# Two GELU feed-forward layers: tokens prepared two groups ahead, and the next attention's preparation a group earlier

**Trace summary.** The page is one execution under the profiler, slowest core; times in us unless marked ns, Lnnn a source line. Parts: engine busy times, 40 slices in busy tenths (PEclk is TensorE's granted clock), DMA queues, the critical chain, the costliest instruction groups (busy, mean ns, idle before and its releaser), DMA issues. The chain is left out here.

```text
span 1166.7 us, 35875 instructions
## 1 busy us (share of the span) xinstructions
PE 880.3 (75%) x14275; PEld 673.0 (58%) x14340; DVE 833.5 (71%) x2256; ACT 712.0 (61%) x1487; POOL 568.6 (49%) x600
## 2 busy tenths in 40 slices
PE   3677668879999665678888579998739966777776
PEld 2455557746777544356665346775538843555675
DVE  4677756878878697678886577766747667787565
ACT  4686556666555665576648466657537765865554
POOL 3464835556657355164352422122453547658475
PEclk9799768888999976799999789989859996985689
DMA  5145133241111100100001000000023231112120
GB/s 134 54 127 68 56 99 115 58 84 38 30 29 29 33 23 19 44 32 13 4 4 47 1 2 4 4 4 2 13 85 117 76 77 32 37 30 72 45 73 20
DMA packets 63584, 53.48 MB, mean 46 GB/s; under 512 B 14480, under 2 KB 51859, under 8 KB 63293
## 3 DMA queue, kind: packets, MB, share of 16 engines
q1 hardware_dynamic: 57196, 41.95, 13.7%
q0 software_dynamic: 4544, 8.43, 2.4%
q10 hardware_dynamic: 1683, 0.81, 0.3%
HBM read 34.53 MB, written 17.24 MB: 44 GB/s over the span
## 5 line engine op out<-in xcount | busy, mean ns | idle before, releaser
L1461 ACT ACTIVATE area<-psum 128x512 bf16<-128x512 f32 (+2 forms) x164 | 85.8, 538 | 126.0 <-PE psum L786 68.2
L2087 DVE TENSOR_TENSOR area<-psum,area 128x512 bf16<-128x512 f32 (+3 forms) x156 | 92.9, 619 | 40.6 <-ACT area L1461 39.2
L2750 DVE TENSOR_TENSOR area<-area 128x512 bf16<-128x512 f32 x106 | 76.1, 722 | 45.7 <-ACT area L1973 31.7
L1645 ACT ACTIVATE area<-psum 77x1024 f32<-77x1024 f32 (+1 forms) x96 | 92.8, 1017 | 20.9 <-PE psum L939 13.2
L1370 PE MATMUL psum<-xT_hi,moe 128*128 128x128 bf16 x848 | 100.3, 230 | 3.7 <-DVE xT_lo L2087 1.9
L2867 POOL TENSOR_TENSOR moe<-stage,moe 128x512 bf16<-128x512 f32 x47 | 54.2, 1157 | 81.7 <-ACT moe L1456 81.6
L2995 POOL TENSOR_TENSOR area<-area 128x640 bf16<-128x640 f32 x64 | 79.6, 1264 | 14.9 <-ACT area L1804 14.9
L1388 PE MATMUL psum<-moe,area 128*128 x424 | 85.9, 283 | 0.7 <-DVE area L2750 0.6
L1370 PE MATMUL psum<-xT_lo,moe 128*128 128x128 bf16 x424 | 86.1, 230 | 0.0
L2860 POOL TENSOR_SCALAR rstd<-moments 128x4 f32<-128x4 f32 (+1 forms) x49 | 13.5, 275 | 144.8 <-DVE moments L2072 144.3
L1370 PEld LDWEIGHTS psum<-xT_hi,moe 128*128 x848 | 77.7, 104 | 8.6 <-issue 5.5
(11 more groups left out here) (287 smaller groups left out, 3063.8 us busy)
## 6 DMA issues: line engine op xcount, KB each, us to landing
stage<-in_w_L0m SPq DMA_DIRECT2D x16, 256.0 KB, 2.9
area<-sorted_in SPq DMA_DIRECT2D x16, 256.0 KB, 3.8
sorted_out<-area SPq DMA_DIRECT2D x16, 256.0 KB, 2.5
stage<-in_w_L2m SPq DMA_DIRECT2D x16, 256.0 KB, 2.7
stage<-in_w_L3m SPq DMA_DIRECT2D x16, 256.0 KB, 2.8
sorted_in<-area SPq DMA_DIRECT2D x2, 1472.0 KB, 7.8
stage<-in_w_L2a SPq DMA_DIRECT2D x8, 320.0 KB, 3.3
wide_rows<-area SPq DMA_DIRECT2D x2, 960.0 KB, 10.9
```

Of the source, the lines that this page charges most:

```text
L1461: ins = act.activation(out, bank, ACT.Copy)
L1645: act.activation(A.PF[n % 4][0:A.L, :].rearrange("p (k n) -> p k n", k=2), K.ST[0:A.L, 2 * half:2 * half + 2, :], ACT.Exp, scale=A.scale). ...
L2087: ins = dve.tensor_tensor(out, bank, high, ALU.subtract)
L2750: dve.tensor_tensor(R.HL[u], R.HF[u], upper(R.HF[u]), ALU.subtract).then_inc(K.tile_split, tiles.one())
```

**Old kernel.**

| what | before |
|---|---|
| median of 3 runs | 1165.6 us (1162.85 to 1166.56) |
| profiled execution, its own time | 1168.46 us |
| span of the profiled execution | 1166.7 us |
| mean granted TensorE clock | 0.873 of full speed |
| TensorE busy | 880.3 us (75%) |
| VectorE busy | 833.5 us (71%) |
| ScalarE busy | 712.0 us (61%) |
| GpSimd busy | 568.6 us (49%) |
| first GELU layer, first to last hidden product | 623.25 to 645.16 us |
| second GELU layer, first to last hidden product | 795.90 to 818.41 us |

**Reference program.**

```python
def block(x, y, ...):                       # first y = x (self attention), then y = context
    xn, yn = layernorm(x) * gx + bx, layernorm(y) * gy + by
    ...                                     # 16 heads of 32, softmax, causal mask in the first
    x_out = x + o @ li1_w + li1_b
    h = gelu((layernorm(x_out) * g3 + b3) @ li2_w + li2_b)      # 128 -> 512
    return x_out + h @ li3_w + li3_b                            # 512 -> 128

n1 = layernorm(x) * ln1_g + ln1_b
x1 = x + block(n1, n1, ...)                 # first GELU layer at its end
n2 = layernorm(x1) * ln2_g + ln2_b
x2 = x1 + block(n2, context, ...)           # second GELU layer at its end
x3 = x2 + experts(layernorm(x2), ...)       # routed layer
```

**Modification.** In the two GELU layers the tokens of group 1 are turned, scaled and split at the layer's start, and those of group g + 2 behind the hidden products of group g. The norm of group 2 and its moments move into the end of the attention before, and the moments of group 3 to the start of the layer. In the first GELU layer, the second norm's moments of groups 0 and 1, its scaled tokens, and the next attention's own first moments and shift all move one group up; the last products of the layer then come behind them on VectorE. The layer with `N.pwl` keeps its order.

```diff
--- before.py
+++ after.py
@@ -1286,11 +1286,14 @@
                 ins = products(bank[:, D * j:D * j + D], terms)
             filled(ins, name, "y", g)
 
+        if not N.pwl:
+            tokens_turned_for(N, 1)
         for g in range(NG + 1):
             if g < NG:
                 hidden(g, range(2 if N.pwl else FC))
-                if g + 1 < NG:
-                    tokens_turned_for(N, g + 1)
+                turned = g + 1 if N.pwl else g + 2
+                if turned < NG:
+                    tokens_turned_for(N, turned)
                 if N.pwl:
                     hidden(g, range(2, FC))
             if g >= 1:
@@ -1714,6 +1717,8 @@
                     normed(A.next.name, A.next.source, g, behind=(name, A.last_turn, g + 2))
             if b == B + 2:
                 layer_tokens(A.next, 0, A)
+            if b == B + 3 and not A.next.pwl:
+                normed(A.next.name, A.next.source, 2)
             for n in K.loads_of(name, b):
                 split_weights(n, lent)
         end()
@@ -1907,22 +1912,27 @@
 
         if N.pwl:
             rounded_hidden(0, 0)
+        else:
+            layer_tokens(N, 1)
         for g in range(NG + 1):
             if N.pwl and g == NG:
                 rounded_result(NG - 2)
             if g < NG:
                 hidden(g)
-                if not N.pwl and g + 1 < NG:
-                    layer_tokens(N, g + 1)
                 if not N.pwl and g + 2 < NG:
-                    normed(name, N.source, g + 2)
-            if g == NG - 1 and N.next is not None:
+                    layer_tokens(N, g + 2)
+                if not N.pwl and g == 0:
+                    normed(name, N.source, 3)
+            if N.next is not None and g == (NG - 1 if N.pwl else NG - 2):
                 prepared(N.next, 0)
+            if N.next is not None and not N.pwl and g == NG - 1:
+                prepared(N.next, 1)
             for n in K.loads_of(name, g):
                 split_weights(n)
         if N.next is not None:
             normed(N.next.name, N.next.residual, 0, behind=(name, "x", NG - 2))
-            prepared(N.next, 1)
+            if N.pwl:
+                prepared(N.next, 1)
         if N.pwl:
             rounded_result(NG - 1)
         if N.then is not None:
@@ -2338,6 +2348,11 @@
             if b == B - 2:
                 for g in range(2):
                     shift_of(g, first[g])
+            if b == B and not A.next.pwl:
+                sem.wait_ge(*K.emptied_at((name, "out", 3 * GB - 1)))
+                first.append(norm_stats(A.next.source, 2))
+            if b == B + 1 and not A.next.pwl:
+                shift_of(2, first[2])
             if b == B + 2:
                 layer_tokens(A.next, 0)
         if not A.upright:
@@ -2570,19 +2585,25 @@
                 sem.wait_ge(K.base_added, number["added", g])
             empty(dve.tensor_tensor(acc, acc, v, ALU.add), key)
 
+        if not N.pwl:
+            number[3] = norm_stats(N.source, 3)
+            layer_tokens(N, 1)
         for g in range(NG + 1):
             if g < NG:
-                if g + 2 < NG:
+                if N.pwl and g + 2 < NG:
                     number[g + 2] = norm_stats(N.source, g + 2)
                 hidden(g)
-                if g == NG - 1 and N.next is not None:
+                if N.next is not None and g == (NG - 1 if N.pwl else NG - 2):
                     prepare(N.next, 1, 0)
-                if not N.pwl and g + 1 < NG:
-                    layer_tokens(N, g + 1)
+                if N.next is not None and not N.pwl and g == NG - 1:
+                    prepare(N.next, 1, 1)
+                    number["next"] = first_moments(N.next)
+                if not N.pwl and g == 0:
+                    shift_of(3, number[3])
+                if not N.pwl and g + 2 < NG:
+                    layer_tokens(N, g + 2)
                 if not N.pwl:
                     source_added(g)
-                if not N.pwl and g + 2 < NG:
-                    shift_of(g + 2, number[g + 2])
             if N.then is not None and g == 3:
                 for r in (0, 1):
                     shift_of(r, routed_norm[N.then.name, r])
@@ -2590,17 +2611,20 @@
                 contract(g - 2)
             if g >= 1:
                 finish(g - 1)
-                if g == NG and N.next is not None:
+                if g == NG and N.next is not None and N.pwl:
                     shift_of(0, first_moments(N.next))
                     prepare(N.next, 1, 1)
                     prepare(N.next, 2, 1)
                 if not N.pwl or g == NG:
                     contract(g - 1)
-                if g == NG - 2 and N.next is not None:
+                if N.next is not None and g == (NG - 2 if N.pwl else 1):
                     next_moments(0)
-                if g == NG - 1 and N.next is not None:
+                if N.next is not None and g == (NG - 1 if N.pwl else 2):
                     next_moments(1)
                     prepare(N.next, 2, 0)
+                if N.next is not None and not N.pwl and g == NG - 1:
+                    shift_of(0, number["next"])
+                    prepare(N.next, 2, 1)
             if N.then is not None and g == 2:
                 for r in (0, 1):
                     tokens_stats(N.then, r)
@@ -2968,6 +2992,8 @@
             if b == B - 3:
                 for g in range(2):
                     rstd(slice(0, 128), group(g))
+            if b == B and not A.next.pwl:
+                rstd(slice(0, 128), group(2))
             for n in K.loads_of(A.name, b):
                 split_weights(n)
         end()
@@ -3026,8 +3052,9 @@
             prepare_sort(N.then)
         for g in range(NG + 1):
             if g < NG:
-                if g + 2 < NG:
-                    rstd(slice(0, 128), group(g + 2))
+                coming = g + 2 if N.pwl else 3 if g == 0 else NG
+                if coming < NG:
+                    rstd(slice(0, 128), group(coming))
                 for c in range(FC if N.pwl else 0):
                     n = FC * g + c
                     _, _, y0, step = N.PW[n % 4]
@@ -3036,8 +3063,9 @@
             if N.then is not None and g == 2:
                 for r in (0, 1):
                     rstd(slice(0, 128), group(r))
-            if g in (NG - 2, NG - 1) and N.next is not None:
-                prepare(N.next, 0, g - NG + 2)
+            step = g - (NG - 2 if N.pwl else 1)
+            if step in (0, 1) and N.next is not None:
+                prepare(N.next, 0, step)
             for n in K.loads_of(N.name, g):
                 split_weights(n)
         if N.next is not None:
```

**Predicted.** The prediction took a chain of small steps, not TensorE, to bound the first GELU layer's end, with TensorE idle 10.39 us. Terms -9 - 1 + 1 - 2 = -11 us gave 1154.6 us, 8 in 10 between 1150 and 1159.

**After the run.** Faster: a run takes 0.59% less time than it did.

The change makes the kernel faster: 1159.1 us (median of 20 runs, 1152.25 to 1163.28) against 1165.9 us before (20 runs, 1158.06 to 1168.6), a ratio of 0.9941 with a 95% interval of 0.9926 to 0.9955, 6.8 us between the medians. The profiled execution took 1160.82 us, its span is 1159.1 us, and the mean granted clock is 0.875 (before 0.873).

The account below looks back on a forecast made before the run.

Parts of the forecast that it names:

- The end of the layer: End of first GELU layer: preparation moves under earlier products, leaving an addition (about 0.7 us) and handover (0.6 us); -9 us.
- Inside the layers: Both GELU layers: 2.49 us token wait goes, about 2 us returns at the third turn ahead; -1 us in all.
- The attention ends: Both attention ends: group 2's norm delays each layer about 0.5 us; moments and power mostly in idle time; +1 us.
- The clock: Next attention after the first GELU layer: without the idle the clock should stay up; -2 us.
- The other side that the forecast named: Attention-end chains several us longer each, VectorE sums waiting behind scaling, eating the 9 us: 1168 us; slower given 0.03.

**Why the prediction was wrong.**

The forecast was 1154.6 us in a range of 1150 to 1159; measured was 1159.1. The direction and the main mechanism were right. The main cause of the gain is that the next attention's preparation no longer stands behind the first layer's last products: TensorE's idle time there fell from 10.39 to 2.10 us. With that part alone the kernel took 0.9959 of the time before (interval 0.9934 to 0.9983), with the tokens ahead alone 1.0009 (0.9983 to 1.0036). Two steps failed. The moments and the root at the ends of the two attentions were put at nothing because they would run mostly in idle time; the root, by its place in GpSimd's order, cost about 2.1 us. And the clock was to give 2 us back; no gain from it can be shown.

- **The end of the layer, forecast -9 us.** The forecast left one addition and a handover of 0.6 us of the idle time. The idle time fell by 8.3 us. But 0.78 us came back as a new wait just ahead of the last products: the scaling now runs beside the low parts of the hidden values, and one subtraction on VectorE took 1.76 us beside an addition on GpSimd, where the others took about 0.69. Net -7.5 us. What is left behind the last product is 2.10 us and not 1.3, since VectorE's scaling by the gain and GpSimd's last addition of group 1 still end there. Part of that is a wait in VectorE's order: the scaling stands behind a shift for which VectorE sat idle 0.64 us. Putting the scaling first was not tried.
- **Inside the layers, forecast -1 us in all.** Too small. The forecast took the wait of 2.49 us off each layer and put one of 2 us at the turn of group 3. That wait exists (1.83 us at full clock, 1.20 where the layer began at the lower clock), though its release is a PSUM bank that a GELU empties. But two further waits of 0.43 us, ahead of the hidden products of groups 2 and 3, went as well. At full clock the first layer took 30.85 us with the old token order (the preparation alone moved) and 29.23 with the tokens two ahead (the change with the root later), the second 27.95 and 26.33: 1.6 us each, -3.2 in all.
- **The attention ends, forecast +1 us.** This is the step that failed most. The forecast gave the extra norm of group 2 on ScalarE 0.5 us at each end, and that was about right: the step from an attention's last addition to the layer's first work takes 0.76 us in place of 0.38 to 0.40, twice. It called the moments and the root work "mostly in idle time", which they are by GpSimd's busy share. But the root was placed ahead of the low parts that TensorE waits for, and GpSimd took them in that order: TensorE waited 1.56 us at the first end, where the kernel before shows no wait. The end of the first attention, from the same VectorE reduction to the last addition, grew from 26.96 to 28.30 us; that of the second, at full clock, from 9.72 to 10.53 us. Together about +3 us. Moving only the root and its shift two batches later, with VectorE's moments left in place, took the end of the first attention back to 26.8 us and the kernel from 0.9941 to 0.9892 of the time before; side by side on one chip it was 0.9939 without and 0.9878 with that move.
- **The clock, forecast -2 us.** No gain can be counted. The four turns behind the shorter idle time did run at the full clock (0.66 us, not 1.12), but in the same profile the products 4.5 us later ran at the lower level (0.63 us each in place of 0.38), and the second attention as a whole had 0.90 of full speed (before 0.91). Two profiles of the same changed kernel had 0.90 and 0.95 there. Over all runs the mean granted clock was 0.876 (20 runs) and 0.880 (6 runs) with the change, and 0.878 before (23 and 17 runs). In the first layer the clock even took something back: it was full there in the kernel before, and with the change it fell to the lower level for a while, once at the layer's start and once behind the wait ahead of group 3, so that the layer took 29.74 and 30.84 us in place of 29.23.

With every term at the full clock the sum is -7.5 - 3.2 + 3 = -7.7 us; with the 0.5 or 1.6 us that the first layer lost to the clock it is -7.2 or -6.1 us, and measured were -6.8 us. The misses are +1.5, -2.2, +2 and +2 us, and the gain inside the layers, three times the forecast, made up for one of them by luck. The other side that the forecast named, 1168 us, had the place right, longer chains at both attention ends, but not the size.

What stays open: the later root is worth 2 to 3 us in the traces' terms and 4 to 7 us by the medians and ratios. Part of the rest may be the clock. With the tokens two ahead, none of the six GELU layers in the three profiles with the root where the change put it ran at full clock throughout, and four of the six in those with the root two batches later did. Whether the missing wait keeps the clock up, or these profiles are too few, was not tried.

**What to carry to other kernels.**

Work that moves into an engine's idle time is not free because the engine is idle. Here a root of 1.3 us on an engine that was busy 49% of the time cost about as much at the end of the first attention, because it stood, in that engine's order, ahead of work that another engine was about to wait for, and itself waited for a third. So for every moved operation, look for the next instruction on the same engine and its consumer, not for the busy share. Count a gain from the clock only when several profiles of the same kernel agree on it.

**What the runs showed of the hardware.**

- Two engines slowed each other. VectorE's subtraction of 128x512 float32 with both inputs in SBUF took 1.76 us beside GpSimd's addition of the same size, and 0.66 to 0.69 otherwise; GpSimd's addition took 1.46 us against 1.26 for the next one. The subtractions just before it, beside GpSimd's root of 128x4 values, kept their 0.68 to 0.69 us; there it was the root that took longer, 1.33 us and not 1.04. The Trainium skill (GPSIMD Engine Reference, Key points) says that GpSimd shares its SBUF interfaces with VectorE and contends with VectorE instructions that have two SBUF inputs; the trace agrees, with the 1.76 us.
- The granted clock of the same stretch of the same program was 0.90 in one execution and 0.95 in another, and 5.35 us of the stretch went with it (136.15 and 130.80 us). The Trainium skill (TensorE: Matmul & The Clock Gate, Part 1) says of the first matmuls of a kernel that the number of slow ones varies from run to run; the two profiles show such a difference in the middle of one.
- The power step of a root of 128x4 values on GpSimd took 1.04 us, as long as the low parts of 128x512 values.
